# A joint Newton iteration, a mask on ScalarE and a later down product in a four-layer graph network on one Trainium2 core

## The chip, the core and the metric

The kernel runs on one core of a Trainium2 chip. The metric is the device time of one execution in microseconds, lower is better. The core has TensorE for matrix products, VectorE and ScalarE for elementwise work, GpSimd, which here issues gathers and scatters, and SyncE, which issues DMAs. Each engine runs its own instruction stream in order; the streams meet at semaphores.

## What is computed

The input is `x`, 128 blocks of 128 nodes with 128 features, and an adjacency of 128x128 per block. Each of four layers normalises the rows of `x` and adds a branch to it:

```python
x = x + _L0_gnn_ref(_layernorm(x), adj, ...)   # graph attention in a block
x = x + _L0_ffn_ref(_layernorm(x), ...)        # GAT scores over 524288 edges gate 4 experts, top 2
x = x + _L1_gnn_ref(_layernorm(x), adj, ...)   # 8-head transformer layer, masked by neighbours
x = x + _L1_ffn_ref(_layernorm(x), ...)        # shared expert + 8 routed experts, top 2
```

The parts that matter here, from the last three:

```python
scores = _layernorm(agg, ln_gamma, ln_beta).reshape(M, HEADS, NUM_EXPERTS).mean(1)   # L0_ffn
allowed = (adj > 0) | (jnp.swapaxes(adj, 1, 2) > 0) | eye                              # L1_gnn
scores = jnp.where(allowed[:, None], scores, -jnp.inf)
attn = jax.nn.softmax(scores, axis=-1)
x = _layernorm(x + attn_out, ln1_g, ln1_b)
x = _layernorm(x + ff, ln2_g, ln2_b)
shared = gelu(x @ W1s + b1s) @ W2s + b2s                                               # L1_ffn
```

## The kernel before

**First half** (up to about 1500 us): the first layer, chunk by chunk (four blocks each, 32 chunks), the experts' rows of the second, and a sort of the edges by target. The change doesn't touch it.

**Second half, a pipeline over chunks.** `iteration(i, G, D, E, F, H)` is written out once for each engine; in turn `i` five stages work on five chunks:

- G, chunk i: the edges of its four blocks, in groups of 9 x 128. Here each block has two groups, so a turn has eight and the whole loop 256. GpSimd gathers a group's source rows with nine indirect DMAs (line 623) into one of two stage buffers; SyncE copies them into a ring of eight groups and signals `ring_filled`. VectorE's `group` weights the rows (`pairw` line 1685, `weight`, value 0), builds the one-hot rows `Og`, splits the values into bf16 parts ("parts"), and builds the one-hot columns of the group after next ("OT_after_next", line 1628). TensorE's `group` makes the next group's target scores (line 1070) from the one-hot columns, then the sums of the group before (line 1087) from "parts". VectorE frees the ring slot with `Og`.
- D, chunk i-1: VectorE reduces the sums to `agg` (line 1727), runs the GAT softmax, layer norm, top 2 and gate, adds the experts' rows to `X` and normalises. TensorE makes the neighbour mask (a count of adj, its transpose and the identity in bank pS1), v, k and q. Then four rounds, one for each block: eight heads' scores on top of `negb`, a maximum on VectorE (`greatest`, line 1715), exponentials on ScalarE (line 817), transposes, context. `negb` is the mask as 0 or -1e30, made by VectorE at line 1789.
- E, chunk i-2: the last two contexts, the attention's output product, `a1`, its normalisation `n1` and the transposed copy `n1T`.
- F, chunk i-3: up products with relu, down product, `a2`, norm, the addition to `X`, `norm3`, the normalised row `xr` (which also goes to DRAM), its transpose `xT3`, and the router's product.
- H, chunk i-4: the router's gate and top 2 (`top2`), the shared expert (up, gelu, and down in bank pB0), the slots in the experts' lists, and the addition of the shared rows to `X` (`shared`, line 1808).

The eight groups lie in eight slots, `first_group(q)` and `other_groups(q)` for q = 0 to 3; between them stands the other stages' work, in an order written by hand that differs from engine to engine. Around the second slot pair and the scores TensorE's order is: v, k, q; H's down products (lines 1245 and 1250); `first_group(2)`; E's output product (line 1260); `scores(0)`; `other_groups(2)`; transposes and `scores(1)`; F's transpose of `xr`; `first_group(3)`.

A layer norm's statistics are `stats(chain, src, k)`: four `bn_stats`, four `bn_aggr`, twelve operations of `newton` for the inverse root on [128, 4], and a bias. Every dependent step on VectorE waits for a semaphore that the one before it counts up (`do`); a chain's steps per turn are the constants `PER_D`, `PER_E`, `PER_F`, `PER_H`.

**Behind the loop**, SyncE waits for the last chunk's `agg`, reads the listed rows back and GpSimd scatters them to the experts' regions (line 632, 256 scatters). Meanwhile the pipeline drains in four turns without groups. Then come the routed experts' tiles, whose rows are scattered and finally added.

## Time and profile before

| | |
|---|---|
| median of 3 runs | 5752.45 us (5747.79 to 5758.56) |
| the profiled execution | 5748.12 us, its span 5746.4 us |
| busy, share of the span | TensorE 74%, VectorE 64%, GpSimd 51%, ScalarE 37% |
| mean granted TensorE clock | 0.754 of full speed |
| 1600 to 4900 us | the pipeline over chunks |
| 5200 to 5746 us | the experts' tiles and the final sums |

The profile is of one execution. Busy shares are means over stages that are limited by different things. In a timeline row, the figure before the arrow in brackets is the engine's idle time before the instruction and behind it stands what ended it; "issue" means that nothing the profile shows was waited for. A name such as `spare` or `big` is a memory area that serves many tensors in turn. A matrix product in fp32 shows as two records each.

### The profile page before, as it was taken

How to read it: one execution, taken by the hardware profiler on the slowest of the kernel's cores; microseconds unless marked ns; L12 is line 12 of the kernel's file. 1: busy time of each engine (PE TensorE's matmuls, PEld its weight loads, DVE VectorE, ACT ScalarE, POOL GpSimd, SP SyncE). 2: the span in 40 equal slices, each digit the busy share in tenths (PEclk: the TensorE clock that was granted, in tenths of full speed). 3: DMA queues.
4: the chain of work that ended last, by engine and by line, in shares of the span. 5: the costliest groups of instructions: out<-in, count | busy, mean ns of one | idle time of the engine just before them, and what ended most of it. 6: DMA issues, size and time to landing. Idle time of an engine off the chain costs nothing.

```text
span 5746.4 us, 110435 instructions
## 1 busy us (share of the span) xinstructions
PE 4268.4 (74%) x26415; PEld 3008.6 (52%) x26416; DVE 3657.8 (64%) x10334; ACT 2149.5 (37%) x4451; POOL 2933.2 (51%) x2874
## 2 busy tenths in 40 slices
PE   1777777776257888887888888888888887239993
PEld 1555555554134555555555555555555555127772
DVE  8898878876446676666766667666676665202223
ACT  1545555554112333333333333333333334114441
POOL 0000000000477777777777777777767735755552
PEclk8878888887556667777677777777767777669997
DMA  3010000100633333333333333333333322244447
GB/s 110 30 37 35 30 28 28 37 28 32 102 57 64 60 67 59 60 67 61 66 58 60 67 62 65 58 58 65 60 65 58 58 55 68 83 111 142 139 137 228
DMA packets 503237, 395.76 MB, mean 69 GB/s; under 512 B 176382, under 2 KB 404494, under 8 KB 502174
## 3 DMA queue, kind: packets, MB, share of 16 engines
q0 software_dynamic: 91136, 67.31, 11.9%
q1 hardware_dynamic: 273630, 184.58, 11.3%
q10 hardware_dynamic: 137920, 137.36, 8.6%
q8 instruction: 244, 4.00, 0.3%
q14 instruction: 307, 2.51, 0.1%
HBM read 263.68 MB, written 96.50 MB: 63 GB/s over the span
## 4 chain that ended last, share of the span: by engine, by line
PE 46%; DVE 24%; issue 11%; POOL 6%; ACT 5%; DMA 4%; DVEq 2%; SPq 1%; ACTq 1%; POOLq 0%
PE p L1324 4%; DVE spare L1365 4%; PE pS L1122 4%; POOL spare L623 3%; PE pS L966 3%; POOL xslot L632 3%; PE p L1087 3%; PE p L1134 2%; PE psG L1317 2%; PE pS L1317 2%; PE pS L1189 2%; PE p L978 2%; PE psG L1070 2%; PE p L1250 2%; PE p L1197 2%
## 5 line engine op out<-in xcount | busy, mean ns | idle before, releaser
L623 POOL DMA_INDIRECT spare<-node_rows,gidx x2304 | 2388.1, 1036 | 781.1 <-issue 670.9
L1365 DVE TENSOR_TENSOR spare<-spare 128x2048 f32<-128x2048 f32 (+1 forms) x442 | 748.9, 1744 | 34.3 <-ACT spare L667 27.2
L608 POOL PARTITION_ALL_REDUCE gmall<-gmx x1 | 2.3, 2312 | 1413.2 <-DVE gmx L1544 1413.2
L1070 PE MATMUL psG<-dm,words 128*128 x6939 | 320.2, 170 | 268.9 <-DVE words L1628 199.9
L1070 PEld LDWEIGHTS psG<-dm,words 128*128 (+1 forms) x6939 | 289.9, 102 | 323.2 <-issue 301.1
L1134 PEld LDWEIGHTS p<-vext,spare 128*128 128x128 f32 x2048 | 388.0, 289 | 99.4 <-issue 98.8
L1134 PE MATMUL p<-vext,spare 128*128 128x17 f32 x2048 | 390.9, 339 | 58.0 <-issue 40.8
L643 POOL DMA_INDIRECT yrows<-big,small x288 | 282.8, 982 | 272.4 <-DVE sm L1879 200.1
L1087 PE MATMUL p<-spare,Og 128*128 x2304 | 378.2, 214 | 35.0 <-issue 19.7
L1623 DVE SCALAR_TENSOR_TENSOR Og<-ring_dst,pair_base,iota_rel 128x1152 bf16 x256 | 363.1, 1419 | 0.3 <-issue 0.3
L817 ACT ACTIVATE big<-pS,nmax 128x128 f32<-128x128 f32 x1024 | 277.0, 382 | 223.5 <-DVE nmax L1715 222.3
L632 POOL DMA_INDIRECT xslot<-spare x256 | 252.8, 987 | 196.7 <-issue 196.0
L659 ACT ACTIVATE spare<-p 128x512 f32<-128x512 f32 x256 | 148.8, 594 | 507.9 <-PE p L1129 506.6
L1087 PEld LDWEIGHTS p<-spare,Og 128*128 x2304 | 229.2, 100 | 177.7 <-issue 51.4
L1685 DVE TENSOR_TENSOR pairw<-ring,psG 128x72 f32 x256 | 59.9, 234 | 411.4 <-SPq L516 143.5
L1715 DVE TENSOR_REDUCE nmax<-pS 128x8 f32<-128x1024 f32 x128 | 156.7, 1225 | 250.2 <-PE pS L1122 246.5
L1885 DVE TENSOR_TENSOR big<-p,small 128x512 f32<-128x512 f32 x72 | 49.8, 692 | 402.1 <-PE p L1324 402.1
L966 PE MATMUL pS<-xTb,big 128*128 128x512 f32 x512 | 272.2, 659 | 0.0
L1324 PE MATMUL p<-spare,hid 128*128 128x128 f32 x2304 | 269.0, 275 | 0.0
L942 PE MATMUL p<-ident,big 128*128 128x128 f32 x128 | 35.6, 434 | 306.2 <-ACT big L742 306.2
L1324 PEld LDWEIGHTS p<-spare,hid 128*128 128x128 f32 x2304 | 262.9, 192 | 0.0
L978 PE MATMUL p<-big,hid 128*128 128x128 f32 x2048 | 262.7, 281 | 0.0
(418 smaller groups left out, 8961.4 us busy)
## 6 DMA issues: line engine op xcount, KB each, us to landing
spare<-dst_line ACTq DMA_DIRECT2D x259, 288.0 KB
spare<-in_m_W SPq DMA_DIRECT2D x148, 256.0 KB, 3.5
spare<-node_rows,gidx POOLq DMA_INDIRECT x2304
expert_rows<-yb SPq DMA_DIRECT2D x32, 1024.0 KB, 4.3
yb<-expert_rows ACTq DMA_DIRECT2D x32, 1024.0 KB
ring<-spare SPq DMA_DIRECT2D x256, 126.0 KB
ring<-xslot SPq DMA_DIRECT2D x74, 264.0 KB
spare<-yrows SPq DMA_DIRECT2D x32, 512.0 KB, 8.4
```

The costliest lines, as they stand in the source:

```text
L623: pool.indirect_dma_start(out=stage[:, h, 0, k, :], out_offset=None, in_=node_rows, in_offset=bass.IndirectOffsetOnAxis(ap=gidx[:, h, k:k ...
L632: pool.indirect_dma_start(out=xslot, out_offset=bass.IndirectOffsetOnAxis(ap=row[:, ROW + o:ROW + o + 1].bitcast(U32), axis=0), in_=row[:, ...
L643: pool.indirect_dma_start(out=yrows, out_offset=bass.IndirectOffsetOnAxis(ap=dest[h][:, q:q + 1], axis=0), in_=yst[h][:, q, :], in_offset= ...
L817: m = act.activation(pexp[:, k, :], pS[:, k, :], ACT.Exp, bias=nmax[:, q, k:k + 1])
L966: pe.matmul(pS[:, 4 * f:4 * f + 4, :], w["f_W1"][:, e, f, :], xTb[:, :], start=True, stop=True).then_inc(TE.sem, 1)
L978: m = pe.matmul(p7[:, q * P:(q + 1) * P], hid[:, f, q * P:(q + 1) * P], w["f_W2"][:, e, f, :], start=False, stop=(f == 1), skip_group_chec ...
L1070: m = pe.matmul(d8[:, bass.ds(g % 2, 1), k * 8:(k + 1) * 8].rearrange("p o f -> p (o f)"), OT[:, bass.ds(g % 2, 1), k * P:(k + 1) * P].rea ...
L1087: m = pe.matmul(sums[:, q * 3 * VW:(q + 1) * 3 * VW], og(g)[:, k, :], values[:, :, :, k, :].rearrange("p o s f -> p (o s) f"), start=False ...
L1134: m = pe.matmul(ctxp[:, head * (HD + 1):(head + 1) * (HD + 1)], PTs[:, head, :], vext[:, q, head, :], start=True, stop=True)
L1324: m = pe.matmul(out[:, q * P:(q + 1) * P], hid1[:, f, q * P:(q + 1) * P], tile_W2[h][:, f, :], start=(f == 0 and q == 0), stop=(f == FC - ...
L1365: m = vec.tensor_tensor(y[o], x[0], x[1], op)
L1623: return vec.scalar_tensor_tensor(Og[:, bass.ds(g % OGS, 1), :, :].rearrange("p o k e -> p (o k) e"), dst, pair_base[:, bass.ds(g >> 1, 1) ...
```

## The change

It touches only the second half.

- **Joint Newton.** `stats` is split into `moments` and the rest. F's moments (of `X`, for `norm3`) and E's (of `a1`, for `norm1`) go into one tensor `mv_two`, and one `newton` on [128, 8] with its own chain `cN` serves both, behind E's moments. `norm3` is so signalled after `other_groups(2)` instead of before it.
- **Mask on ScalarE.** `negb` becomes Relu(1 - count), made by ScalarE before its copy of v; the -1e30 goes into `far_ident`, which takes the identity's place as weights in `scores`.
- **Fewer short VectorE operations.** `top2` writes the bf16 choice `selb` itself, instead of a cast later; the means' factors 1/16 and 1/4 go into operations that are there anyway (`scalar_tensor_tensor`, `newton`'s `scale`, the exponential's `scale`).
- **Down products later.** H's down products move behind `first_group(2)`, E's output product and `scores(0)`.
- **Orders.** In a group, VectorE builds the one-hot columns right behind `weight`. F's transpose of `xr` goes behind `probs_and_scores(1)`. The transpose of `n1` and its copy move from the end of E's turn to the start of F's, one turn later. ScalarE does both halves of PT0, then `xr` and its DMA, then `exp(1)`; and `n1` and `xT3` behind PT1.

```diff
@@ semaphores: names in order
-        VG = Steps(sem("vector_g"), ["weights", "parts", "OT_after_next"])
+        VG = Steps(sem("vector_g"), ["weights", "OT_after_next", "parts"])
...
@@ ScalarE, iteration
+                if F:
+                    copy(AF, f_, "n1T", n1T, pB0[:, :], (TF, "n1T"))
...
-                    act.activation(small2[:, 0:Q * E0], small[:, 0:Q * E0], ACT.Exp).then_inc(AD.sem, 1)
+                    act.activation(small2[:, 0:Q * E0], small[:, 0:Q * E0], ACT.Exp, scale=1.0 / H0).then_inc(AD.sem, 1)
...
                 other_groups(1)
                 if D:
+                    act.wait_ge(TD.sem, TD.at(d, "mask"))
+                    act.activation(negb, pS1, ACT.Relu, bias=one[:, 0:1], scale=-1.0).then_inc(AD.sem, 1)
                     copy(AD, d, "v", ...)
...
                     probs_T(AD, d, "PT0a", TD, pT)
+                    probs_T(AD, d, "PT0b", TD, pT)
                 if F:
                     act.wait_ge(VF.sem, VF.at(f_, "norm3"))
                     act.wait_ge(xrow_out, 16 + 16 * f_)
                     normalised(AF, f_, "xr", xr, ...)
-                if D:
-                    probs_T(AD, d, "PT0b", TD, pT)
-                if F:
                     act.wait_ge(AF.sem, AF.at(f_, "xr"))
                     act.dma_start(by_block[:, bass.ds(f_ * Q + DUMMIES, Q), 0:P], ...).then_inc(xrow_out, 16)
-                    copy(AF, f_, "xT3", xTb[:, :], pB0[:, :], (TF, "xT3"))
+                if D:
+                    exp(1)
+                first_group(3)
+                if D:
+                    probs_T(AD, d, "PT1a", TD, pT)
+                    probs_T(AD, d, "PT1b", TD, pT)
                 if E:
                     act.wait_ge(VE.sem, VE.at(e, "norm1"))
                     normalised(AE2, e, "n1", a1, lambda q: a1[:, q * P:(q + 1) * P], 3)
-                if D:
-                    exp(1)
-                first_group(3)
-                if D:
-                    probs_T(AD, d, "PT1a", TD, pT)
-                    probs_T(AD, d, "PT1b", TD, pT)
-                if E:
-                    copy(AE2, e, "n1T", n1T, pB0[:, :], (TE2, "n1T"))
+                if F:
+                    copy(AF, f_, "xT3", xTb[:, :], pB0[:, :], (TF, "xT3"))
@@ TensorE, iteration
-                        pe.matmul(out, identb[:, :], negb[...]...)
+                        pe.matmul(out, far_ident[:, :], negb[...]...)
...
                 first_group(0)
+                if F:
+                    if H:
+                        pe.wait_ge(VF.sem, VF.at(h, "gexp"))
+                    pe.wait_ge(AE2.sem, AE2.at(f_, "n1"))
+                    turn(pB0, a1, TF)
...
-                    pe.wait_ge(VD.sem, VD.at(d, "negb"))
+                    pe.wait_ge(AD.sem, AD.at(d, "none_allowed"))
                     pe.matmul(pS1, w["a_Wqkv"][:, 0:P], xT[:, :], start=True, stop=True).then_inc(TD.sem, 1)
+                first_group(2)
+                if E:   (the output product, pB1)
+                if D:
+                    pe.wait_ge(AD.sem, AD.at(d, "q"))
+                    scores(0)
                 if H:   (the down products, pB0)
-                first_group(2)
-                if E:   (the output product, pB1)
-                if D:
-                    pe.wait_ge(AD.sem, AD.at(d, "q"))
-                    scores(0)
                 other_groups(2)
@@ VectorE
+            def moments(chain, src, to):
+                (four bn_stats, a wait, four bn_aggr into `to`, a wait)
+            def stats(chain, src, k):
+                moments(chain, src, mv)
+                newton(chain, mv[:, :, 1], ..., rs[k])
+                return vec.scalar_tensor_tensor(nbias[k], mv[:, :, 0], -1.0, rs[k], ALU.mult, ALU.mult)
...
-                    do(cg, vec.tensor_tensor(weight[:, :], pairw[:, :, 0], pairw[:, :, 1], ALU.max))
+                    cg.count(vec.tensor_tensor(weight[:, :], pairw[:, :, 0], pairw[:, :, 1], ALU.max))
+                    vec.wait_ge(row_dst_in, 16 * (g + 3))
+                    vec.sem_inc(passed, 1)
+                    onehot_columns(g + 2).then_inc(VG.sem, 1)
+                    cg.wait(vec)
+                    vec.sem_inc(passed, 1)
...
-                    vec.wait_ge(row_dst_in, 16 * (g + 3))
-                    onehot_columns(g + 2).then_inc(VG.sem, 1)
...
-                    top2(cH, gates[:, :, :], E1, sel8)
+                    sig(VH, h, "sel", top2(cH, gates[:, :, :], E1, selb[:, :, :]))
...
-                    sig(VH, h, "sel", vec.tensor_copy(selb[:, :, :], sel8))
...
-                    do(cD, vec.tensor_scalar(sm[:, 0:Q], sm[:, 0:Q], 1.0 / 16, None, op0=ALU.mult))
-                    do(cD, vec.tensor_tensor(s3, s3, sm[:, 0:Q]..., ALU.subtract))
+                    do(cD, vec.scalar_tensor_tensor(s3, sm[:, 0:Q]..., -1.0 / 16, s3, ALU.mult, ALU.add))
...
-                    do(cD, vec.tensor_scalar(sm[:, 0:Q], sm[:, 0:Q], 1.0 / 16, None, op0=ALU.mult))
-                    inv_sqrt(cD, sm[:, 0:Q])
+                    inv_sqrt(cD, sm[:, 0:Q], 1.0 / 16)
...
-                    do(cD, vec.tensor_scalar(scr, scr, 1.0 / H0, None, op0=ALU.mult))
...
-                    vec.wait_ge(TD.sem, TD.at(d, "mask"))
-                    sig(VD, d, "negb", vec.tensor_scalar(negb, pS1, 0.5, -FAR, op0=ALU.is_lt, op1=ALU.mult))
...
-                    sig(VF, f_, "norm3", stats(cF, lambda q: at_block(f_, q), 2))
+                    moments(cF, lambda q: at_block(f_, q), mv_two[:, 0:Q, :])
                 if H:   (wait for the down products, add them to X)
                 other_groups(2)
                 if E:   (a1)
-                    sig(VE, e, "norm1", stats(cE, lambda q: a1[:, q * P:(q + 1) * P], 3))
+                    moments(cE, lambda q: a1[:, q * P:(q + 1) * P], mv_two[:, Q:2 * Q, :])
+                if E or F:
+                    newton(cN, mv_two[:, :, 1], nb_two[:, 0, :], nb_two[:, 1, :], nb_two[:, 2, :], nbi_two[:, :], rs_two[:, :])
+                    if F:
+                        sig(VF, f_, "norm3", shift(0))
+                    if E:
+                        sig(VE, e, "norm1", shift(1))
                 if D:
                     greatest(1)
```

In brackets stands what is unchanged and left out. The setup gains three short operations (`one`, `far_ident`, `mv_two`).

## Rows read from the trace of the kernel before

**Rows 1.** Gathers (line 623) in two stretches: start:end, us, busy (count), clock, DMA share, GB/s.

```profile
1907.00:3400.00 1493.00, 1154.11 (x1113) 0.72 0.38 63
3400.00:4661.90 1261.90, 918.60 (x890) 0.72 0.36 61
```

**Rows 2.** Timeline of VectorE, the reduction to `agg` (line 1727): start, us, what, idle before.

```profile
1912.10 0.40 DVE L1727 TENSOR_REDUCE ones_zero<-p 128x80 f32<-128x240 f32 x1
...
3141.50 0.40 DVE L1727 TENSOR_REDUCE ones_zero<-p 128x80 f32<-128x240 f32 x1
...
3243.15 0.40 DVE L1727 TENSOR_REDUCE ones_zero<-p 128x80 f32<-128x240 f32 x1
...
4772.27 0.41 DVE L1727 TENSOR_REDUCE ones_zero<-p 128x80 f32<-128x240 f32 x1 [1.06 <-issue]
```

**Rows 3.** Timeline of VectorE, first group product after the prologue.

```profile
1908.12 0.23 DVE L1685 TENSOR_TENSOR pairw<-ring,psG 128x72 f32 x1 [4.75 <-SPq L516]
```

**Rows 4.** Timeline: VectorE, last group product; GpSimd, first scatter.

```profile
4763.74 0.23 DVE L1685 TENSOR_TENSOR pairw<-ring,psG 128x72 f32 x1 [0.94 <-PE psG L1070]
...
4777.24 1.02 POOL L632 DMA_INDIRECT xslot<-spare  x1 [115.37 <-issue]
```

**Rows 5.** Timeline of VectorE's gate chain, and TensorE's up product behind it.

```profile
3145.43 0.18 DVE L1736 CAST selb<-pos_a 128x32 bf16<-128x32 f32 x1
...
3152.31 0.23 DVE L1762 TENSOR_SCALAR scores<-scores 128x16 f32<-128x16 f32 x1
...
3155.27 2.07 PE L1173 MATMUL p<-spare,a_W 128*128 128x512 f32 x2 [2.85 <-ACT dn L659]
```

**Rows 6.** Timeline up to the first scores: TensorE, ScalarE's query copy, VectorE's first maximum.

```profile
3185.45 1.15 PE L1245 MATMUL p<-m_b,dn 9*128 9x128 f32 x8
...
3190.20 0.93 PE L1070 MATMUL psG<-dm,words 128*128 x27
...
3194.03 1.74 PE L1260 MATMUL p<-a_Wo,bufA 128*128 128x128 f32 x8
...
3190.00 0.72 ACT L865 ACTIVATE xT<-pS,a_bqk 128x512 f32<-128x512 f32 x1
...
3199.05 1.23 DVE L1715 TENSOR_REDUCE nmax<-pS 128x8 f32<-128x1024 f32 x1 [5.24 <-PE pS L1122]
```

**Rows 7.** Timeline of VectorE between the first and the second maximum.

```profile
3204.21 0.17 DVE L1391 TENSOR_SCALAR nb_<-mv 128x4 f32<-128x4 f32 x1
...
3207.39 0.69 DVE L1808 TENSOR_TENSOR X<-p,X 128x512 f32 x1 [0.23 <-DVE nbias L1413]
3209.02 0.24 DVE L1685 TENSOR_TENSOR pairw<-ring,psG 128x72 f32 x1 [0.94 <-DVE X L1808]
...
3209.83 0.35 DVE L1688 TENSOR_TENSOR spare<-ring,weight 128x180 f32 x1 [0.35 <-DVE weight L1686]
...
3217.74 0.16 DVE L1413 SCALAR_TENSOR_TENSOR nbias<-mv,rs 128x4 f32<-128x4 f32 x1
```

**Rows 8.** Timeline of ScalarE around the exponentials, and TensorE's third transposes.

```profile
3209.18 0.41 ACTq L886 DMA_DIRECT2D xrows<-spare  x1
...
3217.94 1.65 ACT L790 ACTIVATE bufD<-bufD,nbias,rs 128x128 f32<-128x128 f32 x4 [7.12 <-DVE nbias L1413]
3219.50 1.36 ACT L817 ACTIVATE big<-pS,nmax 128x128 f32<-128x128 f32 x5
...
3227.63 1.66 ACT L817 ACTIVATE big<-pS,nmax 128x128 f32<-128x128 f32 x6
...
3231.29 0.64 PE L1129 MATMUL p<-ident,big 128*128 128x128 f32 x4
```

**Rows 9.** Timeline: the mask on VectorE, and ScalarE's next copy.

```profile
3180.86 0.68 DVE L1789 TENSOR_SCALAR parts<-pS 128x512 bf16<-128x512 f32 x1
...
3183.32 0.60 ACT L659 ACTIVATE vext<-pS 128x512 f32<-128x512 f32 x1 [5.54 <-PE pS L1235]
```

**Rows 10.** All engines in the TensorE stretch: us, busy (count) per engine, clock, DMA, GB/s.

```profile
3155.20:3199.05 43.85, 41.36 (x265) 28.64 (x266) 29.48 (x110) 18.84 (x31) 33.97 (x33) 0.75 0.42 75
```

More of the change, by code:

```diff
@@ L278, in program @@
         tri = sb("tri", [P, P], BF16)
+        one = sb("one", [P, 1])
         meta = sb("meta", [P, Q, 6])
@@ L1164, in iteration @@
                 if F:
[L1165 removed]
+                    pe.wait_ge(AF.sem, AF.at(f_, "n1T"))
                     for k in range(FC):
@@ L1267, in iteration @@
                     probs_and_scores(0)
-                if F:
-                    if H:
-                        pe.wait_ge(VH.sem, VH.at(h, "shared"))
-                    pe.wait_ge(AF.sem, AF.at(f_, "xr"))
-                    turn(pB0, xr, TF)
                 first_group(3)
@@ L1388, in sort_step, with newton @@
                         exchange([x[:, :, i, :] for i in range(2)], [y[:, :, i, :] for i in range(2)], 1 if first else None)
-            def newton(chain, var, v, y, t, ti, out):
-                do(chain, vec.tensor_scalar(v, var, EPS, None, op0=ALU.add))
+            def newton(chain, var, v, y, t, ti, out, scale=None):
+                if scale is None:
+                    do(chain, vec.tensor_scalar(v, var, EPS, None, op0=ALU.add))
+                else:
+                    do(chain, vec.tensor_scalar(v, var, scale, EPS, op0=ALU.mult, op1=ALU.add))
                 do(chain, vec.tensor_single_scalar(ti, v.bitcast(I32), 1, op=ALU.arith_shift_right))
@@ L1466, in _ @@
             do(setup, vec.memset(line_pad[:, :], -1))
+            do(setup, vec.memset(one[:, :], 1.0))
+            do(setup, vec.tensor_scalar(far_ident[:, :], identb[:, :], -FAR, None, op0=ALU.mult))
             for k in range(3):
@@ L1669, in iteration @@
                 d, e, f_, h = i - 1, i - 2, i - 3, i - 4
-                for chain, c, on in ((cD, d, D), (cE, e, E), (cF, f_, F), (cH, h, H)):
+                for chain, c, on in ((cD, d, D), (cE, e, E), (cF, f_, F), (cH, h, H), (cN, e, E or F)):
                     if on:
@@ L1834, in iteration @@
                 vec.sem_inc(passed, 1)
-                for chain, on in ((cD, D), (cE, E), (cF, F), (cH, H)):
+                for chain, on in ((cD, D), (cE, E), (cF, F), (cH, H), (cN, E or F)):
                     if on:
```

87 lines of the change are left out of this document (42 added, 45 removed).

## The prediction, made before the changed kernel ran

> **What bounds the kernel now.** I read four views. First the starts of the reduction that turns a block group's edge sums into `agg`, once per pipeline turn [rows 2]: the 28 turns from 1912.10 to 4772.27 us take 102.15 us each. Then the two places where something else waits for that loop. At the end, the last `agg` at 4772.27 releases the scatter at 4777.24, after 115 us in which GpSimd had nothing [rows 4]; from there scatter, expert tiles and sum run in a fixed order to the end of the span at 5746.4, 974.1 us later. The four turns that drain the pipeline lie beside the scatter. So what the change is worth is how much earlier the last `agg` comes.
>
> Third, the supply. GpSimd gathers nine times per edge group, eight groups per turn. From 1907 to 3400 us it never pauses: 1113 gathers in 1493 us, 1.341 us each, 12.07 per group, **96.6 us per turn** [rows 1]. The turn takes 102.15, so the ring of eight groups fills; afterwards (890 gathers in 1261.9 us, 1.418 each) GpSimd waits for the loop. Before the pipeline is full it was the other way round: the group product at 1908.12 came after 4.75 us of waiting for the ring [rows 3].
>
> Fourth, one turn's chain of work, from the `agg` at 3141.50 to the next at 3243.15, 101.65 us. It alternates: VectorE's small gate operations; a stretch of TensorE from 3155.27 until the first scores [rows 5, 6]; VectorE's normalisations and one edge group up to the second maximum [rows 7]; then exponentials, transposes and scores to the fourth maximum and the next edge group [rows 8]. An engine's share of busy time says little here; what shortens this chain shortens the turn, down to 96.6.
>
> **The change, part by part,** for that one turn.
>
> *Gate chain.* Four small operations leave it: the cast of the choice (3145.43), two scalings by 1/16 and the one by 1/4 (3152.31). A neighbour slot is 0.2 to 0.26 us, so 4 x 0.21 = **0.85**. TensorE's up product waits at its end (2.85 us idle at 3155.27) [rows 5], so it is all on the chain. New ahead of it: the transposes and copy of `n1T` at the turn's start. They fall into what precedes that 2.85 us of idle; a like copy is 0.60 [rows 9] and four like transposes 0.64 [rows 8], so 0 here, and up to 1.2 if the cover were gone.
>
> *The down products.* From 3185.45 to 3190.20, 4.75 us, TensorE adds the shared expert's rows before the edge group, the attention rows and the scores for which VectorE idles 5.24 us at 3199.05 [rows 6]. Moved behind the scores, they free 4.75 if nothing else holds the scores. What is next late: the queries, whose copy starts at 3190.00 and takes 0.72; the attention rows, now done near 3195.7, would be done near 3191.0, and that copy ends at 3190.72. With 0.3 us between them I take 0.1 off: gain **4.65** (4.0 to 4.75). The group's slot work on VectorE, which the attention rows also wait for, comes earlier by the mask below.
>
> Their new reader: VectorE's addition of them to X (3207.39) stands ahead of an edge group. With everything shifted by 4.65, scores end at 3194.4, down products near 3199.3; the moments in front of the addition end near 3199.6. Cost 0, by 0.3 us of cover; if they run at TensorE's upper clock now and at the lower one there, they take twice 4.75 and this cover is gone (rival B).
>
> *Joint Newton.* Between 3204.21 and 3207.39 stand twelve Newton steps and a bias for `norm3` [rows 7]. They go from there and the second set, behind the `a1` moments, serves both (eight columns instead of four: a 128x16 operation takes 0.23 at most [rows 5], a 128x4 one 0.17, so no more than 0.06 each). Gain 3.18 - 0.23 = **2.95**, less 0.2 for a second shift: **2.75**. In exchange `norm3` is no longer early. ScalarE must normalise `xr` (1.65), wait for it and issue its DMA (0.41) before the second exponentials [rows 8]. Before, `n1` stood there: bias at 3217.74, exponentials at 3219.50. Now `norm3` lands where `norm1` did, and the exponentials start 1.65 + 0.15 + 0.41 later: **0.65 lost** (0 to 1). TensorE's group and context before those transposes can start earlier than now, since the group's column one-hot comes earlier.
>
> *`n1` and `xT3` ahead of the third exponentials.* 1.65 and 0.6 us; one 0.6 us copy (`n1T`) leaves that place. Those exponentials start at 3227.63 and would end near 3229.8, and their transposes start at 3231.29 behind other work: 1.5 us of cover for 1.65 to 1.75 of delay. **0.25 lost** (0 to 1.75).
>
> *Column one-hot earlier in each edge group.* It is put into the hole of 0.35 us between the weight and the value [rows 7]. I take 0.2 of 0 to 0.35 per group, and count two of the eight groups, the one ahead of `a1` and the one ahead of `agg`, since behind the others VectorE waits for TensorE anyway: **0.4**. The one-hot also waits for its row of targets earlier than now; as the code issues that load in the slot of the group before, I take nothing for it, and a gain of 0 for the whole reordering as the low end.
>
> *Mask on ScalarE.* 0.68 us leaves VectorE (3180.86), about as much goes to ScalarE, which idles 5.54 us before the copy that follows [rows 9]; both are off the chain: 0, and at most 0.15 should it delay the keys. The Trainium skill's page "ScalarE: Activation LUTs", section "Rules for kernel authors", says to do relu on VectorE, since it is faster per element; by it the edit costs ScalarE time. The rows say that the time is idle anyway, and the sum is the same by either.
>
> Sum: 0.85 + 4.65 + 2.75 + 0.4 - 0.65 - 0.25 = 7.75 us. The mean turn would be 102.15 - 7.75 = **94.4**, under the supply's 96.6. The bound changes over to the gathers, and 2.2 us per turn of what is saved turn into waits for the ring.
>
> **Forecast (A).** At the supply's pace, the last group, 223 groups after that of 1908.12, starts at 1908.12 + 223 x 12.07 = 4599.7. From it to the last `agg` are 8.53 us [rows 4]: 4608.2, earlier by 164.1. The profiled execution took 5748.12 (span 5746.4), so 5584.0; the median of the runs, 5752.45, is 4.3 above it: **5588**. Low end: gathers that VectorE's operations disturb less. By the busy share, 1154.11/1113 = 1.037 against 918.60/890 = 1.032 per gather [rows 1], 0.05 per group, 11 us in all: 5577, say **5575**.
>
> **Rivals.**
> B: the loop stays the bound. The down products run at the lower clock beside the scores and VectorE waits for them ahead of the edge group. For: the TensorE stretch ran at 0.75 of full clock [rows 10], so a good part is at the lower level, and which part is not fixed. Price up to 4.75 - 0.3 = 4.45 per turn: 98.85, gain 28 x 3.3 = 92, **5660**. Should the third exponentials' 1.5 us show too: 100.35, 5702. It decides from 2.2 us per turn. Against: it supposes that all of them lose the upper level in every turn, while only half of the stretch ran at the lower one.
>
> C: no change within 0.2%. The scores aren't released by the move since another wait ends just as late (queries, slot work), and ScalarE's new order eats the Newton gain. It needs 7.75 us of new waits per turn; the two margins I found (0.1 and 0.3 us) are thin, but what stands behind them is short. 5752.
>
> D: slower. TensorE's clock. The stretch of 43.85 us is at 0.75 on average, so half of it, some 22 us, ran at the upper level. Each such microsecond that falls to the lower level costs one. From 7.75 on it eats everything; if 12 fell, the turn would be 106.4 and the time 5752 + 28 x 4.25 = **5871**. Against: the idle pieces of TensorE get shorter, not longer. The Trainium skill's page "TensorE: Matmul & The Clock Gate", section "Part 1: The HAM clock gate", says that the throttled state is the default and activity releases it; by that rule D would be nearly excluded and the time would stay that of A. The rows alone, with long busy pieces at the lower clock, leave it a small chance.
>
> **How the numbers follow.** A 0.60; B, between 5588 and 5702, 0.27; smaller gains by several of the unknown ends 0.04; C 0.04; D 0.05. Likeliest: 5588. The range 5575 to 5680 holds A and most of B; a tail above is left out. Faster 0.91, same 0.04, slower 0.05; 0.2%, 11.5 us, is about what a measurement of this kernel tells from none.
>
> **What the profile after would show.** Right: gathers without pause up to the end of the loop, at 12.07 us per group, and the last near 4590; group products that wait for the ring in most turns; turns of 96.6; the first maximum about 5.5 us nearer to `agg`; the end 974 us after the last `agg`. B would show GpSimd waiting for the ring again, a turn of 97 to 100, and VectorE idle before the addition to X. Wrong altogether: a first maximum that hasn't moved, or a wait for `n1T` in front of the up products.

## The result, and the profile after

The changed kernel takes **5573.97 us** in the median (5568.21 to 5577.29), the one before 5753.57 (5747.79 to 5758.56): ratio **0.9687**, 95% interval 0.967 to 0.9704. The profiled execution took 5568.21 us (span 5566.5). The forecast was 5588 with a range of 5575 to 5680; the result lies one microsecond under the range.

The gathers (line 629 now) in three stretches, with the columns of [rows 1]:

```profile
1500.00:1907.00 407.00, 313.69 (x307) 0.60 0.38 61
1907.00:3400.00 1493.00, 1151.32 (x1121) 0.74 0.40 66
3400.00:4590.00 1190.00, 904.80 (x878) 0.74 0.39 65
```

The same 1493 us hold 1121 gathers in place of 1113 [rows 1], 1.332 us each, 11.99 per group, and they go on without pause up to the last, where GpSimd waited for the loop before. Next, single instructions of VectorE (first groups of a turn and reductions to `agg`) and of GpSimd in their timelines:

```profile
1907.64 0.40 DVE L1740 TENSOR_REDUCE ones_zero<-p 128x80 f32<-128x240 f32 x1
...
3056.45 0.23 DVE L1695 TENSOR_TENSOR pairw<-ring,psG 128x72 f32 x1 [4.56 <-issue]
...
3060.43 0.40 DVE L1740 TENSOR_REDUCE ones_zero<-p 128x80 f32<-128x240 f32 x1
...
3151.61 0.23 DVE L1695 TENSOR_TENSOR pairw<-ring,psG 128x72 f32 x1 [1.60 <-issue]
...
3155.48 0.40 DVE L1740 TENSOR_REDUCE ones_zero<-p 128x80 f32<-128x240 f32 x1
...
4581.37 0.23 DVE L1695 TENSOR_TENSOR pairw<-ring,psG 128x72 f32 x1 [1.04 <-SPq L522]
...
4591.63 0.41 DVE L1740 TENSOR_REDUCE ones_zero<-p 128x80 f32<-128x240 f32 x1 [1.06 <-issue]
...
4571.67 0.94 POOL L629 DMA_INDIRECT spare<-node_rows,gidx  x1 [0.30 <-issue]
4596.60 1.02 POOL L638 DMA_INDIRECT xslot<-spare  x1 [23.98 <-issue]
```

28 turns from 1907.64 to 4591.63 are **95.86 us** each (102.15 in [rows 2]). The last of the 28 has no group of a next chunk ahead of its `agg` and is shorter, 90.3 us; the other 27 are 96.06 us each, and nine gathers at 12.01 us per group make 96.05 us per turn. The last group product waits for the ring (SPq), the last gather is followed by 24 us of idle and the scatter; in [rows 4] GpSimd had been idle for 115. From the last `agg` to the end it is 974.8 us (974.1 before). That the supply sets the pace now shows in a second way: from the end of a group's ninth gather to VectorE's product on the group, the mean over each turn stays between 12 and 19 us throughout the loop, so the rows are used about as soon as they are there. Note the two first groups of a turn: idle ahead of them is 4.56 us in one turn and 1.60 in the next. Two turns are written out in the loop's body, and the longer gap is the one where it jumps back.

The two places that the prediction worked on, in the turn from 3060.43, TensorE and VectorE first:

```profile
3107.49 2.08 PE L1257 MATMUL p<-a_Wo,bufA 128*128 128x128 f32 x8
...
3113.59 1.15 PE L1267 MATMUL p<-m_b,dn 9*128 9x128 f32 x8
3114.67 3.84 PE L1272 MATMUL p<-spare,hid 128*128 128x128 f32 x32
...
3113.70 1.23 DVE L1728 TENSOR_REDUCE nmax<-pS 128x8 f32<-128x1024 f32 x1 [2.97 <-PE pS L1129]
...
3119.00 0.69 DVE L1813 TENSOR_TENSOR X<-p,X 128x512 f32 x1 [0.23 <-DVE mv_two L1413]
```

The down products (lines 1267, 1272) start as the first maximum does, end near 3118.5, and VectorE's addition to X comes right behind its own moments. The attention rows (line 1257) take 2.08 us, 1.74 in [rows 6]. Then VectorE, ScalarE and TensorE around the joint Newton chain and the exponentials:

```profile
3126.89 0.17 DVE L1393 TENSOR_SCALAR nb_two<-mv_two 128x8 f32<-128x8 f32 x1
...
3129.30 0.36 DVE L1822 SCALAR_TENSOR_TENSOR nbias_two<-mv_two,rs_two 128x4 f32<-128x4 f32 x2
3129.79 1.22 DVE L1728 TENSOR_REDUCE nmax<-pS 128x8 f32<-128x1024 f32 x1
...
3129.68 1.65 ACT L796 ACTIVATE spare<-X,nbias_two,rs_two 128x128 f32 x4 [4.50 <-DVE nbias_two L1822]
...
3132.02 2.18 ACT L823 ACTIVATE big<-pS,nmax 128x128 f32<-128x128 f32 x8 [0.69 <-ACT spare L796]
...
3139.48 1.63 ACT L796 ACTIVATE bufD<-bufD,nbias_two,rs_two 128x128 f32<-128x128 f32 x4
...
3141.49 2.16 ACT L823 ACTIVATE big<-pS,nmax 128x128 f32<-128x128 f32 x8
...
3143.71 0.81 PE L1136 MATMUL p<-ident,big 128*128 128x128 f32 x4
```

ScalarE starts `xr` 2.8 us behind the chain's first instruction and the second exponentials 2.34 behind `xr`; the third stand behind `n1` and `xT3`, as forecast.

How far each step of the turn stands behind `agg`, as means over 22 turns from the starts in the timeline, against the prediction's running sum:

| behind `agg`, us | before | changed | moved | forecast |
|---|---|---|---|---|
| first maximum | 57.54 | 52.74 | -4.80 | -5.50 |
| addition of the down products | 65.68 | 58.13 | -7.55 | -8.45 |
| second maximum | 76.32 | 68.93 | -7.39 | -8.45 |
| third maximum | 84.79 | 77.96 | -6.83 | -7.80 |
| fourth maximum | 93.52 | 87.11 | -6.41 | -7.55 |
| group ahead of the next `agg` | 98.43 | 92.22 | -6.21 | -7.75 |

(The forecast's 0.2 for the columns ahead of `a1` stands in the second maximum's line, that ahead of `agg` in the last.) The shape is the predicted one. Two sizes aren't: 0.7 is missing at the first maximum, and the columns' 0.4 doesn't show. The attention rows still start 5.51 us nearer to `agg` (47.00 in place of 52.51, means over the same turns), as forecast for the first maximum. Then they take 2.03 us in place of 1.46, at a mean granted clock of 0.52 in place of 0.80, and from their end to the maximum it is 3.71 us in place of 3.57: that is the missing 0.7.

### The profile page after: what moved, and what is told of

It is laid out like the page before. It is cut to its first block, busy times and chain, and to the rows that moved or that the text cites. A ratio compares the mean times of both kernels' runs of the same rounds, so it can differ in the third digit from the quotient of the medians.

```text
span 5566.5 us, 109850 instructions
## 1 busy us (share of the span) xinstructions
PE 4214.7 (76%) x26352; PEld 2972.1 (53%) x26416; DVE 3548.0 (64%) x9805; ACT 2176.8 (39%) x4483; POOL 2915.5 (52%) x2874
## 3 DMA queue, kind: packets, MB, share of 16 engines
HBM read 263.68 MB, written 96.50 MB: 65 GB/s over the span
## 4 chain that ended last, share of the span: by engine, by line
POOL 32%; PE 22%; issue 18%; DVE 12%; DMA 10%; ACT 3%; SPq 3%; POOLq 0%; DVEq 0%; ACTq 0%
POOL spare L629 29%; DMA spare<-node_rows,gidx 5%; PE p L1325 5%; DVE spare L1366 4%; POOL xslot L638 3%; PE pS L973 3%; DMA ring_dst<-sorted_dst 2%; PE psG L1318 2%; PE pS L1318 2%; PE p L985 2%; DMA gidx<-sorted_src 1%; SPq L499 1%; PE p L949 1%; PE p L1010 1%; ACT big L748 1%
## 5 line engine op out<-in xcount | busy, mean ns | idle before, releaser
L1077 PE MATMUL psG<-dm,words 128*128 x6939 | 302.2, 169 | 159.4 <-DVE words L1638 80.4
L1077 PEld LDWEIGHTS psG<-dm,words 128*128 (+1 forms) x6939 | 274.7, 100 | 216.5 <-issue 197.1
L1141 PEld LDWEIGHTS p<-vext,spare 128*128 128x128 f32 x2048 | 344.8, 260 | 67.3 <-issue 66.9
L1141 PE MATMUL p<-vext,spare 128*128 128x17 f32 x2048 | 343.5, 314 | 36.0 <-issue 31.3
```

The lines of the kernel that those rows point to most:

```text
L1077: m = pe.matmul(d8[:, bass.ds(g % 2, 1), k * 8:(k + 1) * 8].rearrange("p o f -> p (o f)"), OT[:, bass.ds(g % 2, 1), k * P:(k + 1) * P].rea ...
L1141: m = pe.matmul(ctxp[:, head * (HD + 1):(head + 1) * (HD + 1)], PTs[:, head, :], vext[:, q, head, :], start=True, stop=True)
```

## The experiments

Fourteen kernels ran, timed beside the kernel before. A turn is the mean of the last 28 from `agg` to `agg`. "Filled" stands for four products that nobody reads, put into an idle time of TensorE; the two kernels with eight gathers ran twice each, the others four to six times.

| kernel | median us | ratio to before | turn us |
|---|---|---|---|
| before | 5753.57 | | 102.15 |
| changed | 5573.97 | 0.967 to 0.9704 | 95.86 |
| changed, eight gathers | 5522.14 | 0.9584 to 0.9619 | 95.70 |
| changed, columns last | 5654.98 | 0.982 to 0.9847 | 98.70 |
| changed, down products first | 5701.19 | 0.9909 to 0.9936 | 100.40 |
| changed, two Newton chains | 5626.10 | 0.9773 to 0.9799 | 97.90 |
| changed, mask on VectorE | 5600.20 | 0.9728 to 0.9754 | 96.90 |
| changed, long gate chain | 5628.44 | 0.9772 to 0.9801 | 97.67 |
| changed, rows first | 5702.20 | 0.9899 to 0.9927 | 100.34 |
| changed, products late | 5563.04 | 0.9656 to 0.9682 | 95.78 |
| before, down products behind | 5643.68 | 0.9788 to 0.9818 | 98.50 |
| before, columns early | 5770.65 | 1.0023 to 1.0047 | 103.19 |
| before, both of these | 5654.06 | 0.9817 to 0.9844 | 99.32 |
| columns last, filled | 5609.62 | 0.9738 to 0.9764 | 97.01 |
| changed, filled | 5592.60 | 0.9708 to 0.9738 | 96.71 |
| changed, eight gathers, filled | 5554.72 | 0.964 to 0.9675 | 96.50 |

**Supply or loop?** Eight of nine gathers (the kernel leaves out the ninth gather of every group, and only its pace is of use):

```
-                    for k in range(GT):
+                    for k in range(GT - 1):
```

> The changed kernel with 8 of the 9 gathers of each group (the ninth slot keeps what lay there, so every ninth edge of a destination has another row's values): the supply is then 8 x 1.33 = 10.7 us per group, 85.3 us per turn, and can't set the pace. What is left is the loop's own turn. Theory (supply sets the changed kernel's pace, the loop's own turn is what the sum of the forecast gave): turns of 94.4 us, 1.5 us under 95.9, 31 turns x 1.5 = 45 us less, 5525 to 5530 us. Rival (the loop's own path sets the pace and the gathers only keep step): turns stay 95.9 us, 5565 to 5575 us. Second rival (the terms of the sum were too large and only happened to end near the supply): turns above 95 us, 5550 us or more.

Turns of 95.70, where the theory had 94.4: the first rival has nearly the turn, but not the time, and the second has the turn (above 95) with a time lower than its 5550. Two `agg` of this kernel, in VectorE's timeline:

```profile
1875.38 0.40 DVE L1740 TENSOR_REDUCE ones_zero<-p 128x80 f32<-128x240 f32 x1
...
4555.12 0.41 DVE L1740 TENSOR_REDUCE ones_zero<-p 128x80 f32<-128x240 f32 x1 [1.06 <-issue]
```

The last `agg` is 36.5 us earlier than with nine gathers, and 32.3 of that it has at 1875.38: its turns before were 86 to 89 us, where otherwise the supply holds them. From there on the loop's own turn is 95.70, not 94.4. The changed kernel's supply is 12.01 x 8, about 96.1. So both limits stand within 0.4 us of each other, and the forecast's 2.2 us of room weren't there.

**The columns' place.** Four kernels. Columns last again:

```
                     cg.count(vec.tensor_tensor(weight[:, :], pairw[:, :, 0], pairw[:, :, 1], ALU.max))
-                    vec.wait_ge(row_dst_in, 16 * (g + 3))
-                    onehot_columns(g + 2).then_inc(VG.sem, 1)
...
                     vec.tensor_tensor(value(2), value(1), high(1), ALU.subtract).then_inc(VG.sem, 1)
+                    vec.wait_ge(row_dst_in, 16 * (g + 3))
+                    onehot_columns(g + 2).then_inc(VG.sem, 1)
```

> The changed kernel with one thing undone: the one-hot columns of the group after next stand last in the group again (after the third part of the values), and the weights' maximum is waited for where it stands, as before the change. Theory (the supply of gathered rows sets the pace, and the columns' old place lengthened one gather per group by about 0.28 us): gathers without pause, 12.07 us per group in place of 12.01, so 0.06 x 223 groups = 13 to 18 us more: 5587 to 5592 us, last aggregate near 4606. Rival (the gathers' pace has nothing to do with that place, the 0.06 came from the lighter VectorE as a whole): 5574 us, 12.01 per group. Second rival (the loop's own path sets the pace, and the columns are on it): turns of 97 us or more with pauses between the gathers, 5610 us or more.

1122 gathers in the 1493 us, as many as in the changed kernel, but 81 us more, 2.84 per turn. Here the time from a group's last gather to its product grows from 13 us (mean of a turn) to 95 in the course of the loop: the loop, not the supply, is the slower of the two. My theory of a slowed supply fell; the second rival has the turn and the time, only that the ring takes up the difference and the gathers don't pause. The same part alone in the kernel before:

> The kernel before with one part of the change alone: the one-hot columns of the group after next stand behind the weights' maximum in each group, in place of last. Undoing it in the changed kernel cost 3.0 us per turn. Theory (the columns stand on VectorE's own path in most of the eight groups, and in the new place they fill a wait of 0.35 us): 2.5 to 3.0 us less per turn of 102.15, 28 turns = 70 to 84 us less, 5666 to 5680 us. Rival (as the forecast had it, only two groups of a turn are on the path, 0.4 us per turn): about 5738 us. Second rival (the columns count only once the other parts have taken their share away and VectorE sets the second half): within 0.2% of 5750.

It makes it 0.35% slower, which no theory had. The two kinds of first group on VectorE, in the kernel before:

```profile
3137.51 0.23 DVE L1685 TENSOR_TENSOR pairw<-ring,psG 128x72 f32 x1 [4.66 <-issue]
...
3239.18 0.23 DVE L1685 TENSOR_TENSOR pairw<-ring,psG 128x72 f32 x1 [1.60 <-issue]
```

and in this one:

```profile
2829.03 0.23 DVE L1685 TENSOR_TENSOR pairw<-ring,psG 128x72 f32 x1 [1.61 <-issue]
...
2935.27 0.23 DVE L1685 TENSOR_TENSOR pairw<-ring,psG 128x72 f32 x1 [6.31 <-issue]
```

The gap where the loop jumps back is 5.9 to 6.5 us in nearly every such turn, against 4.5 to 4.9 in the kernel before; 1.6 more in every second turn is 0.8 of the 1.04 per turn. Why that gap grows is open: at 2935.27 the profile names nothing that VectorE waits for, and the group's order alone doesn't do it, as the changed kernel has the same order and 4.5 to 5.2. Together with the down products:

> The kernel before with two parts of the change: the down products behind the first head's scores, and the one-hot columns behind the weights' maximum. Alone, the first took 3.65 us off a turn of 102.15 (98.50), the second added 1.04; in the changed kernel undoing the second cost 2.84. Theory (the columns pay where TensorE is what VectorE waits for, which is so only once the down products are out of its way): 0.5 to 2 us less than 98.50 per turn, 5588 to 5630 us. Rival (the columns cost as much here as alone, and their worth in the changed kernel comes from what the joint Newton or the mask has moved): about 99.5 us per turn, 5665 to 5675 us.

The turn is near the rival's, 99.32, the time 11 us under it; again with gaps of 6.1 to 6.7. And TensorE kept from using the columns early:

```
-                    pe.wait_ge(VG.sem, VG.at(g - 1, "OT_after_next"))
+                    pe.wait_ge(VG.sem, VG.at(g - 1, "parts"))
```

> The changed kernel with VectorE untouched, but TensorE's 27 destination products of a group wait for the group's last VectorE instruction (the third part) again, in place of the one-hot columns that now end 2.9 us ahead of it. With the columns last in the group the changed kernel's turn was 98.70 in place of 95.86 us. Theory (the columns' new place pays by way of TensorE, which can do its products while VectorE still works on the group, and stays at a higher clock): most of it returns, 2 to 2.8 us per turn, turns of 97.9 to 98.7, 5630 to 5655 us. Rival (it pays on VectorE, whose later work begins 0.65 us sooner after each group): turns of 95.9 to 96.2, within 0.3% of 5574.

No loss at all (the interval overlaps that of the changed kernel): what TensorE can start sooner is worth nothing here, or at most the few tenths by which the loop lies under the supply. So in the changed kernel the place pays on VectorE, or through what its timing does later in the turn (below).

**The group's order and the gathers.** One-hot rows ahead of the values:

```
-                    onehot_columns(g + 2).then_inc(VG.sem, 1)
+                    cg.count(onehot_rows(g))
                     cg.wait(vec)
...
-                    onehot_rows(g).then_inc(ring_freed, 1)
+                    onehot_columns(g + 2).then_inc(VG.sem, 1)
...
                     do(cg, vec.tensor_tensor(value(1), value(0), high(0), ALU.subtract))
```

> The changed kernel with a group's VectorE work in another order: products, maximum, one-hot rows, first part of the values, one-hot columns, second part, third part (in place of products, maximum, columns, first part, rows, second, third). In the changed kernel a gather whose later part falls into the stretch rows, second, third part (2.2 us) ends only 0.29 us after that stretch begins its last instruction. Theory (each of these three instructions holds up a gather's end, and they act as one stretch because they stand together): split in two by the first part, the wait per group falls from 0.75 to about 0.4 us, the supply to 11.65 us per group (93.2 us per turn), so the loop's own turn of about 94.4 sets the pace: 28 x 1.4 = 40 us less, about 5535 us. Rival (only the second and third part hold a gather): they stand together here too, and the columns between the parts are added to the stretch: 12.0 to 12.1 per group, 5574 to 5590 us. Second rival (the group's own chain grows, as the second part now waits for the columns as well): the loop's own turn grows by 8 x 0.1 to 0.2 us and the time stays within 0.2% of 5574.

None of the three. The second rival has the direction, but it is much dearer than it had it, 2.3% in place of at most 0.2: from its product to its last instruction a group takes 4.66 us in place of 4.05 (mean), so the turn grows to 100.34. The gathers are 1.334 us apart, as ever: splitting the stretch doesn't help them.

**The down products,** undone in the changed kernel, and done alone in the one before. The edit in the latter, its block being the one from `if H:` to the product with `shared_W2`:

```
-                if H:
-                    pe.wait_ge(AH.sem, AH.at(h, "mixT"))
-                    ...
                 first_group(2)
...
                     scores(0)
+                if H:
+                    pe.wait_ge(AH.sem, AH.at(h, "mixT"))
+                    ...
```

> The changed kernel with the shared expert's down products ahead of the attention output and the first head's scores again, as before the change. Theory (the loop's own turn is about 94.4 us, 1.5 us under the supply's 95.9; the down products put 4.0 to 4.75 us back ahead of the first maximum): turns of 98.4 to 99.2 us, gathers with pauses, 28 turns x 2.5 to 3.3 us = 70 to 92 us more: 5644 to 5666 us. Rival (the loop's own turn has much more room below the supply than reckoned, so that the down products fit into it): 5574 to 5600 us, gathers still without pause.

> The kernel before with one part of the change alone: the shared expert's down products behind the attention output and the first head's scores. Undoing it in the changed kernel cost 4.5 to 4.7 us per turn. Theory (the first maximum comes 4.0 to 4.75 us nearer, and everything after it with it): turns of 97.5 to 98.1 us, 5626 to 5640 us. Rival (VectorE is busy with the last stage's statistics and waits for the down products before it adds them, so the fifth group and the second maximum move less than the first): 2 to 3 us per turn, 5666 to 5694 us.

4.54 and 3.65 us per turn. Undone in the changed kernel it costs 127 us, more than the theory's 70 to 92: that had put the loop's own turn at 94.4, and from the 95.7 found above 4.0 to 4.75 us more give 99.7 to 100.5, where the 100.40 lies. Alone in the kernel before it gives a little less than the theory had (98.50 against 97.5 to 98.1) and more than the rival. In both, the first maximum moves by 3.7 to 3.8 us only, less than the forecast's low end of 4.0. The attention rows start 5.03 us later with the move undone, so 1.3 us of it go where the clock is lower: in the changed kernel the rows take 2.03 us at a mean granted clock of 0.52, with the move undone 1.23 at 0.92, and from their end to the maximum it is 3.71 and 3.19.

**Joint Newton, mask, gate chain,** each undone in the changed kernel:

```
-                    moments(cF, lambda q: at_block(f_, q), mv_two[:, 0:Q, :])
+                    sig(VF, f_, "norm3", stats(cF, lambda q: at_block(f_, q), 2))
...
-                    moments(cE, lambda q: a1[:, q * P:(q + 1) * P], mv_two[:, Q:2 * Q, :])
+                    sig(VE, e, "norm1", stats(cE, lambda q: a1[:, q * P:(q + 1) * P], 3))
```

> The changed kernel with two Newton chains again (one behind each set of moments), everything else as changed, the order on ScalarE too. Theory (one chain of 12 short operations less on VectorE's path ahead of the second maximum, 2.95 us by the rows of before; ScalarE's normalisation ahead of the second exponentials then has its statistics early again and gives 0.3 to 0.65 back): 2.1 to 2.6 us more per turn, 5633 to 5647 us. Rival (the first maximum's wait for TensorE and the wait for the down products cover the first chain, 2.3 us of idle time stand there): 0.3 to 0.8 us per turn, 5580 to 5600 us.

```
-                    act.activation(negb, pS1, ACT.Relu, bias=one[:, 0:1], scale=-1.0).then_inc(AD.sem, 1)
+                    sig(VD, d, "none_allowed", vec.tensor_scalar(negb, pS1, 0.5, None, op0=ALU.is_lt))
```

> The changed kernel with the neighbour mask made on VectorE again (0.69 to 0.9 us in front of the third stage's sum), its value 1 where no neighbour is, as changed. Theory (VectorE is on the path up to the fourth group of the turn, but then waits 2.3 to 2.8 us for the scores, so the mask is covered on either engine): within 0.2% of 5574. Rival (the scores' own start hangs on VectorE by way of the third and fourth group, whose one-hot columns TensorE waits for): 0.7 to 0.9 us per turn, 20 to 25 us more, 5594 to 5599 us.

```
-                    inv_sqrt(cD, sm[:, 0:Q], 1.0 / 16)
+                    do(cD, vec.tensor_scalar(sm[:, 0:Q], sm[:, 0:Q], 1.0 / 16, None, op0=ALU.mult))
+                    inv_sqrt(cD, sm[:, 0:Q])
...
+                    do(cD, vec.tensor_scalar(scr, scr, 1.0 / H0, None, op0=ALU.mult))
...
+                    sig(VH, h, "sel", vec.tensor_copy(selb[:, :, :], pos_a))
```

> The changed kernel with the four small operations of the gate chain back in their places (two scalings by 1/16, the scaling by 1/4, the cast of the choice), everything else as changed. Theory (they are all on the chain up to the first maximum, 4 x 0.21 us, as the forecast had it): 0.85 us per turn, 24 us more, 5598 us. Rival (TensorE's stretch behind them starts late for another reason, or waits for the slot work further on, which takes half of it away): 0 to 0.4 us per turn, 5574 to 5585 us. Second rival (they also shift TensorE's work into a lower clock, as the mask did, whose 0.69 us cost 1.04 per turn): 1.1 to 1.4 us per turn, 5605 to 5613 us.

Newton 2.04 per turn (the theory's turn was 98.0 to 98.5, just missed; the rival is out). The supply is slower in that kernel too, at 12.2 us per group or 97.8 per turn, without a pause, so loop and supply are nearly level again. But its fourth maximum stands 1.82 us further behind `agg` than the changed kernel's, and the time from a group's last gather to its product grows from 13 to 25 us: the loop is the slower of the two, by some tenths per turn. The mask 1.04: the cover I had named doesn't hold it; the fourth group starts 1.23 us later and the first maximum 0.81. The gate chain 1.81, twice its instructions and above the second rival's 1.4 too. Up to the third maximum it is 0.84, the forecast's 0.85; the rest comes behind that, and not in every turn. TensorE in a turn of 95.7 us of that kernel, 68 to 92 us behind `agg` (us, busy, granted clock):

```profile
2559.24:2563.24 4.00, 3.59 (x16) 0.50 0.20 14
2563.24:2567.24 4.00, 1.49 (x6) 0.50 0.47 109
2567.24:2571.24 4.00, 4.00 (x38) 0.83 0.75 84
2571.24:2575.24 4.00, 3.71 (x36) 1.00 0.68 74
2575.24:2579.24 4.00, 4.00 (x10) 0.57 0.31 60
2579.24:2583.24 4.00, 3.74 (x49) 1.00 0.24 14
```

and in one of 98.6:

```profile
2754.22:2758.22 4.00, 3.55 (x16) 0.50 0.21 15
2758.22:2762.22 4.00, 1.69 (x6) 0.50 0.49 124
2762.22:2766.22 4.00, 4.00 (x8) 0.50 0.70 70
2766.22:2770.22 4.00, 3.71 (x49) 0.93 0.35 14
2770.22:2774.22 4.00, 4.00 (x19) 0.50 0.52 121
2774.22:2778.22 4.00, 4.00 (x15) 0.68 0.20 12
```

The first two rows are alike: low clock, and in the second TensorE works 1.5 and 1.7 of 4 us, since it waits for the exponentials. From 76 us on the clock is up (0.83 over the four) in the one while the other stays at 0.50 (0.50 is the lower of TensorE's two levels, 1.2 GHz, and 1.00 the upper, 2.4 GHz). The same score products take 1.02 us or 1.92:

```profile
2568.91 1.02 PE L1129 MATMUL pS<-spare,xT 128*128 128x512 f32 x2
...
2763.99 1.92 PE L1129 MATMUL pS<-spare,xT 128*128 128x512 f32 x2
```

2.9 us are lost there and never made up. Five of the 28 turns are of this second kind, 0.5 us per turn in the mean. On the other side, nine of the 28 turns of the changed kernel go from the third maximum to the fourth in 8.0 us in place of 9.7, with the clock at 1.00 from 84 to 88 us behind `agg`; with the long gate chain only one does. A small shift goes with which of the two happens: apart from the first turn (53.41), the five are those in which the first maximum stands 53.48 to 53.59 us behind `agg`, and in the others it is 53.63 to 53.89.

**Filling the gap.** Is it TensorE's idle time? Four products of 128x512 that nobody reads, behind the first context:

```
                     context(TD, 0)
+                    if H:
+                        pe.wait_ge(VH.sem, VH.at(h, "shared"))
+                        for _ in range(4):
+                            pe.matmul(pB0[:, :], identb[:, :], identb[:, :].unsqueeze(1).broadcast_to([P, Q, P]), start=True, stop=True, skip_group_check=True)
```

> The changed kernel with the one-hot columns last in the group (5654.98 us, turns of 98.70), and in addition four products of 128x512 bf16 that nobody reads, 0.4 to 0.6 us each, on TensorE behind the first head's context, where it otherwise waits 2.5 us for the second exponentials. Theory (the 3 us by which its turns are longer are mostly TensorE's clock, which falls in that idle time and rises again only behind the transposes and the scores): the clock stays up or rises sooner, turns of 95.9 to 97.2, 5574 to 5612 us. Rival (the clock follows something else than this idle time, and the four products only lengthen TensorE's work): turns of 98.7 to 99.3, 5655 to 5675 us.

> The changed kernel with the same four products that nobody reads on TensorE behind the first head's context. Theory (supply and loop set the pace together, 96.0 and 95.7 us per turn, so a sooner clock can give nothing that the gathers do not allow): within 0.2% of 5574, gathers without pause. Rival (the loop alone sets the pace): turns of 94 to 95 us with pauses between the gathers at last, 5530 to 5550 us. Second rival (the products stand in the way of the transposes): 0.3 to 0.6 us per turn more, 5582 to 5590 us.

> The changed kernel with 8 of the 9 gathers of each group (the ninth slot keeps what lay there) and the four products that nobody reads. With eight gathers alone: 5522.14 us, turns of 95.70. Theory (without the supply the loop shows the whole of what the clock takes from it; 8 of the 28 turns of the changed kernel are 98 us or more, the shortest 93.0): turns of 93.0 to 94.5, 5445 to 5490 us. Rival (the clock does not follow this idle time): 95.7 to 96.3 us per turn, 5520 to 5540 us.

With columns last it gives 1.69 of the 2.84 us per turn back, 45 us, by adding work. From 72 to 84 us behind `agg`, in a turn of 99.4 us without the four products:

```profile
3565.12:3569.12 4.00, 2.16 (x11) 0.50 0.53 82
3569.12:3573.12 4.00, 4.00 (x7) 0.50 0.79 115
3573.12:3577.12 4.00, 3.74 (x48) 0.91 0.17 12
```

and in one of 96.1 with them:

```profile
3546.04:3550.04 4.00, 3.87 (x14) 0.50 0.67 81
3550.04:3554.04 4.00, 4.00 (x38) 0.86 0.65 81
3554.04:3558.04 4.00, 3.70 (x37) 0.99 0.55 98
```

The clock is up in the second of the three in place of the third. In the changed kernel the same four products cost 0.86 us per turn, more than even the second rival had, and 0.80 with eight gathers, where neither theory (93.0 to 94.5) nor rival had the time. (The last expectation counts eight long turns in the changed kernel; four of its 28 are 98 us or more.) In both the clock goes the other way: over 20 turns of the changed kernel, the mean clock at 80 to 84 and 84 to 88 us behind `agg` falls from 0.96 and 0.74 to 0.83 and 0.60. It is no recipe; it shows that the clock is part of the turn's length. No kernel was clearly faster than the changed one with all nine gathers.

## Why the prediction was right or wrong, step by step

- **Bound, and what the gain is worth:** right. The end moved by the last `agg` (-180.6) and by +0.7 behind it.
- **The supply's pace, 12.07 per group, and the low end of 0.05 less:** this step failed, and it decided the miss. Measured 12.008; over 223 groups 13.8 us. And I let the count start at 1908.12, while the first group of the changed kernel's full pipeline (3.98 ahead of its `agg` at 1907.64) stands at 1903.66, 4.5 us sooner. 1903.66 + 223 x 12.01 = 4581.9; the row has 4581.37. From it to the last `agg` it was 10.26, not 8.53. Sum: -18.3 + 1.7 + 0.7 = -15.9, but for rounding the way from 5584.0 to 5568.21. The low end's 0.05 per group came from one mean over another stretch of the same trace, and the pace differs far more from kernel to kernel. Over the same 1493 us, with two Newton chains and with the mask on VectorE, with no pause between gathers above 0.8 us in either:

```profile
1907.00:3400.00 1493.00, 1158.12 (x1099) 0.73 0.37 64
1907.00:3400.00 1493.00, 1147.94 (x1130) 0.73 0.38 65
```

  That is 12.23 and 11.89 us per group, some 75 us over the 223 groups. What sets it is open; the columns' place doesn't (1121 and 1122), and neither does VectorE's load alone, as the kernel with the mask on VectorE has more operations there than the changed one and the faster supply.
- **Gate chain 0.85:** its end is 1.1 nearer to `agg`; undone, 1.05 further at the first up product and 0.84 at the third maximum. Right in its place.
- **Down products 4.65 (4.0 to 4.75):** 3.7 to 3.8 at the first maximum. Mechanism right, the size too large and outside its own bounds. Up to the attention rows the sum holds (5.51 nearer, forecast 0.85 + 4.65); what I put at nothing is that these rows and the scores would run at another clock than before: 0.52 in place of 0.80 on the rows, 0.7 us up to the maximum.
- **The addition to X, cover 0.3:** right; it doesn't wait for TensorE beyond 0.23 us.
- **Joint Newton 2.75, and the second exponentials' 0.65:** the addition moved 2.75 more than the first maximum (2.95 forecast there), and 0.56 went again by the third maximum. Right; undone, 2.04 net against 2.10, with a supply that slowed beside it.
- **`n1`, `xT3`:** 0.42 against 0.25, within its bounds.
- **Columns 0.4:** wrong both ways: 1.04 lost alone, 2.84 when undone.
- **Mask 0:** wrong; 1.04 when undone. The Trainium skill's page "ScalarE: Activation LUTs", section "Rules for kernel authors", would have relu on VectorE; here the measurement decides for ScalarE.
- **Loop's own turn 94.4:** 95.70; this step failed too. With it, "2.2 us turn into waits for the ring" was wrong: loop and supply are level, and only some turns wait. That the time still came out 0.25% from the forecast is luck in part: the loop's saving was 6.45 of the forecast 7.75, and the supply's limit happened to lie just above what was left.
- **Rivals:** B's wait ahead of X didn't come. D's mechanism, products that fall to the lower clock, did in a small part: the 0.7 us ahead of the first maximum, and 2.9 us in some turns of the kernel with the long gate chain. The Trainium skill's page "TensorE: Matmul & The Clock Gate", section "Part 1: The HAM clock gate", has activity release the throttle; the filled kernel with columns last agrees, the filled changed kernel shows that it need not pay.

Undone one by one, the five parts cost 2.84 + 4.54 + 2.04 + 1.04 + 1.81 = 12.3 us; together they brought 6.3. In the gate chain the turns of the two kinds show the larger part of the excess to be the clock, and for the columns 1.69 of it answers to the filling; for the rest that is only argued. The changes of order on ScalarE and the move of `n1`'s transpose were never undone by themselves, so their share isn't shown.

## What to carry to other kernels

When a change moves the bound to a second resource, the low end of the forecast hangs on that resource's rate alone: take its spread from several stretches, and count from where the new kernel would start. Where the clock of the matmul engine changes within the chain, turns can come in discrete lengths, as here; parts then don't add, and one part undone tells its price in that surrounding only. Price a move in a group by all the groups of a turn, and test it both alone and undone.

## What the runs showed of the hardware that was not expected

- Where the loop jumps back, VectorE is idle for 4.5 to 4.9 us ahead of its first group in the kernel before, at the inner seam for 1.6; with the columns early in that kernel it is 5.9 to 6.5 at the jump.
- A gather that nothing holds up takes 0.944 us. In the changed kernel, from 1907 to 3400 us, 124 gathers overlapped the second or third part of the values (lines 1708, 1710), and took 0.62 us more on average; most of the long ones end about 0.3 us into the third part. All gathers are 0.305 us apart. The Trainium skill's page "SBUF — State Buffer", section "SBUF: two separate sides", has GpSimd unable to write descriptors while VectorE runs an operation in a 2-port mode. The trace agrees in that gathers get longer beside VectorE's operations; whether the operations here are in such a mode no run shows. The delay comes to 0.65 us (mask on VectorE) to 0.99 us (two Newton chains) per group of nine, and for the orders of a group that were tried to 0.75 to 0.85.
- TensorE's clock splits the turns of one kernel into kinds: with the long gate chain, turns of 95.7 and of 98.6 to 98.8 stand in the same place of the loop's body.
